# The chain of a first layer's output and feed-forward: the bias joined to the residual, quantising from centred rows, scaled fp32 weights, heads copied first

## The chip, the core and the metric

One core of a Trainium2 chip runs the whole program. The metric is the time of one execution on the device in microseconds (us), taken as the median of several runs. Five engines work at the same time and wait for each other by semaphores: TensorE (PE: matmuls and transposes, PEld: the loading of their stationary operand), VectorE (DVE), ScalarE (ACT), GpSimd (POOL) and SyncE (SP, whose queue issues most transfers). Each engine works through its own instructions in the order in which they are written.

## The reference, cut to what matters

The model has two layers, each of them attention over a context and then a feed-forward part. There are 8 sequences of 56 rows, so 448 rows of 256 numbers. The end of the first layer is this:

```python
x = x + tanh(g_xattn[0]) * (heads @ Wp + bp)          # heads: what the attention gives
n = layernorm(x)                                      # (x - mean) / sqrt(var + 1e-5), by row
s = max|n| / 127                                      # by row
xq = clip(round(n / s)) * s
kq = the same for the weights, by column;  bq = the same for the bias
y = relu(xq @ kq + bq)
x = x + tanh(g_ffn[0]) * quantised(y)                 # again by row, to 127 steps
```

The second layer starts with `layernorm(x)`, projects it to queries, keys and values, and attends over 1500 context rows and the 56 new ones.

## The kernel before, in words

The program has four stages. The first three prepare queries, keys and values of the first layer and run its attention (16 heads, 56 tiles of 128 rows). They end at 1136 us of the profiled span. The fourth stage is the block that the change touches; all of it is written out by hand, engine by engine, and the order on an engine is that of the lines.

**Rows and halves.** The 448 rows lie in SBUF as 112 partitions of 4 rows each (`j` = 0 to 3). The chain works on two halves, `r` = 0 with rows 0 and 1 and `r` = 1 with rows 2 and 3. A half is 112x512 numbers. A half goes through each part in this way: TensorE turns its rows into PSUM (`turn_rows`, L1331), ScalarE copies the turned rows to SBUF (`rows_out`, L1273), TensorE multiplies them by weights (`rows_times`, L1338), VectorE works on the product (`products(k, r)` waits for it). Part 1 is `heads @ Wp`, part 2 the feed-forward product, part 3 the turning for the second layer.

**The front of the block.** VectorE divides the last heads by their sums. SP stores them and loads them back regrouped into `att`; the semaphore `att_loaded` tells when they are there. Meanwhile the feed-forward weights are quantised by column: TensorE turns them (L1350), VectorE copies them out, takes the largest and the scale (L1123 to L1126), spreads the scale over 128 columns (`kb`, L1127), rounds through int16 (L1128) and converts to bf16 (L1129). TensorE multiplies `kb` by an identity to have the scale on every row (L1354, copied to `sf_bc` at L1131), turns two of the four matrices of the second layer (L1367), turns the bf16 weights back (L1363) and turns the other two matrices. VectorE copies the bf16 weights out (`k_int`, L1133), waits for `att_loaded` (L1134), scales `att` (L1137, one instruction for each half) and then quantises the feed-forward bias (L1140 to L1144, into `fbq`). ScalarE waits for the four turned matrices and copies all four to `wT` (L1280). Only then does it come to `rows_out(1, aT, r)`.

**A half of part 1 on VectorE.** Two additions of the bias from PSUM (L1149), one instruction that multiplies by the gate and adds the residual (L1151, into `x1`), the layer norm (two `bn_stats` L110, two `bn_aggr` L114, variance plus epsilon L117, a wait for ScalarE's square root L1267, a reciprocal L119, two subtract-and-multiply L121), then `quantise` (largest L1095, scale L1096, reciprocal L1097, rounding to int16 L1098) and a conversion to bf16 (L1156), which frees TensorE's transposes of this half. Half 1 follows the same way.

**A half of part 2 on VectorE.** Two instructions that scale the product by row and by column (L1160), an addition of the bias for both rows (L1163), then the largest, the scale, the rounding (L1170) and the residual (L1174, into `x2`), and the next layer norm. TensorE's projections of the second layer (L1381) start when both halves are turned and copied. After them comes the second layer's attention in 4 groups of 2 sequences; its transfers start when a buffer comes free.

Of the kernel before, what the change touches and what calls it, by code (L numbers as in the profile page):

```python
# [7 lines left out]
ALU = mybir.AluOpType  # L8
ACT = mybir.ActivationFunctionType
# [119 lines left out]
def build(nc, x, ctx, g_xattn, g_ffn, Wq, bq, Wkv, bkv, Wp, bp, ffn_k, ffn_b,  # L129
# [9 lines left out]
    with ExitStack() as whole:  # L139
# [826 lines left out]
        with ExitStack() as c:  # L966
# [16 lines left out]
            k_r16, k_rb = (p1_all[:, 1, i * D:(i + 1) * D].bitcast(t).rearrange("p (c d) -> p c d", d=D) for i, t in enumerate((I16, BF16)))  # L983
            k_int = tensor(c, "k_int", [128, 2, D], BF16)
            kst = tensor(c, "kst", [128, 3, 2], F32)
            kb = tensor(c, "kb", [128, 2, 128], F32)
            sf_bc = tensor(c, "sf_bc", [RT, D], F32)
# [40 lines left out]
            names = ("kT_ready4", "k_rb_ready", "k_back_ready", "kb_ready", "sf_ready", "wT_ready", "wT_copied", "gates_ready")  # L1028
            kT_ready, k_rb_ready, k_back_ready, kb_ready, sf_ready, wT_ready, wT_copied, gates_ready = (sem(c, n) for n in names)
# [58 lines left out]
            def _(dve):  # L1088
# [3 lines left out]
                def quantise(z, src, r):  # L1092

                    J = half(r)
                    step(nc.vector.tensor_reduce(z[:, 0, J], src, AX_X, ALU.max, apply_absolute_value=True))  # L1095
                    step(nc.vector.tensor_scalar(z[:, 6, J], z[:, 0, J], 1.0 / 127.0, 1e-30, ALU.mult, ALU.max))  # L1096
                    step(nc.vector.reciprocal(z[:, 7, J], z[:, 6, J]))  # L1097
                    step(nc.vector.tensor_tensor(r16[:, J, :], src, per_row(z[:, 7, J], D), ALU.mult))  # L1098

# [39 lines left out]
                dve.wait_ge(fb_loaded, 48)  # L1139
# [5 lines left out]
                dve.wait_ge(gates_ready, 1)  # L1145
                for r in range(2):
                    J = half(r)
# [116 lines left out]
            def _(act):  # L1264
# [4 lines left out]
                def rows_out(n, dst, r):  # L1269
# [13 lines left out]
                for r in range(2):  # L1283
                    rows_out(1, aT, r)
# [231 lines left out]
```

## Time and profile before

| | us |
|---|---|
| median of three runs | 1308.41 |
| lowest and highest | 1307.46, 1308.86 |
| profiled execution, whole | 1309.71 |
| its span, first to last instruction | 1308.0 |

Over the whole span the engines are busy for these shares: PE 88%, DVE 86%, ACT 72%, POOL 68%. They are averages over stages of which the first layer's attention is the longest. A row of the timeline reads: start, duration, engine, line, operation, what it writes and reads, shapes, how many instructions are merged into it, and in brackets the idle time of that engine just before and what ended it. A matmul of fp32 operands is two records in the trace, a transpose or a bf16 matmul one. A row of the waits tells which line waited for which, the sum, how often and the longest. In a row of a stretch the clock is the granted share of 2.4 GHz: 1.00 is 2.4 GHz and 0.50 is 1.2 GHz, and values between are means over both.

### The profile page before, as it was taken

To read this page: it belongs to the slowest core of one execution; us is meant where nothing else is said; L and a number is where in the kernel's file an instruction comes from. 1 tells how busy PE (TensorE), PEld (TensorE's weight loads), DVE (VectorE), ACT (ScalarE), POOL (GpSimd) and SP (SyncE) were. 2 spreads that over 40 slices of the span, in tenths; PEclk is the share of its full clock that TensorE was granted. 3 is DMA by queue.
4 is the path that set the end of the run, shared out by engine and by line. 5 is a ranking of instruction groups with operands and counts; after the bars stand their busy time and mean duration, and the time that the engine had idled before them with its cause. 6 is when DMAs were issued, how large, how long until landed. Compare 5 with 4: busy or idle time off the path is not lost. (4 is left out here: it accounts for less than half of the span.)

```text
span 1308.0 us, 30735 instructions
## 1 busy us (share of the span) xinstructions
PE 1151.0 (88%) x9967; PEld 695.7 (53%) x9967; DVE 1128.9 (86%) x1976; ACT 941.6 (72%) x1526; POOL 894.8 (68%) x798
## 2 busy tenths in 40 slices
PE   3999999808999999999999999999999999639954
PEld 2888888601555555555555555555555555424532
DVE  3588888889999999999999999999999999273346
ACT  1244444343999999999999999999999999521213
POOL 2054454662899999999999898999888888610100
PEclk8899999956999999999999999999999999868976
DMA  2355655545666666766767776776767655595900
GB/s 89 127 195 191 210 184 207 139 126 172 136 138 115 137 144 119 142 141 123 138 140 126 135 144 132 125 145 132 131 140 133 119 106 113 111 290 157 277 3 14
DMA packets 418864, 184.63 MB, mean 141 GB/s; under 512 B 376275, under 2 KB 405995, under 8 KB 418776
## 3 DMA queue, kind: packets, MB, share of 16 engines
q1 hardware_dynamic: 395736, 152.82, 54.0%
q10 hardware_dynamic: 19584, 18.44, 4.3%
q0 software_dynamic: 3456, 12.29, 3.8%
q8 instruction: 45, 0.74, 0.2%
q14 instruction: 43, 0.35, 0.1%
HBM read 63.04 MB, written 32.35 MB: 73 GB/s over the span
## 5 line engine op out<-in xcount | busy, mean ns | idle before, releaser
L894 ACT ACTIVATE probs<-x_ps,nbias,sq_tile 128x1000 uint8<-128x1000 f32 x672 | 785.8, 1198 | 25.3 <-PE x_ps L826 14.8
L914 DVE TENSOR_REDUCE mx<-m_ps 128x500 f32 (+1 forms) x1344 | 799.0, 668 | 5.0 <-PE m_ps L818 4.7
L798 POOL CAST probsT<-words 125x1024 bf16<-125x1024 uint8 x672 | 673.6, 1041 | 92.3 <-PE o_ps L838 53.5
L818 PE MATMUL m_ps<-keys,q_stat 128*128 128x500 bf16 x1344 | 488.2, 381 | 32.4 <-PEq L643 23.3
L826 PE MATMUL x_ps<-keys,q_stat 128*128 128x500 bf16 x1344 | 399.4, 379 | 18.4 <-ACT probs L894 12.2
L838 PEld LDWEIGHTS o_ps<-v_int,probsT 125*128 125x128 bf16 x5376 | 294.2, 96 | 198.5 <-POOL probsT L798 4.9
L838 PE MATMUL o_ps<-v_int,probsT 125*128 125x32 bf16 x5376 | 321.2, 177 | 4.6 <-POOL probsT L798 4.6
L818 PEld LDWEIGHTS m_ps<-keys,q_stat 128*128 (+1 forms) x1344 | 130.1, 97 | 178.4 <-DVE mx L914 89.7
L421 PE MATMUL kv_ps<-wkv,v_int 128*125 128x256 f32 x768 | 182.6, 381 | 0.0
L421 PEld LDWEIGHTS kv_ps<-wkv,v_int 128*125 128x125 f32 x768 | 136.0, 189 | 23.4 <-issue 0.4
L894 ACT ACTIVATION_READ_ACCUMULATOR probs<-x_ps,nbias,sq_tile (+1 forms) x672 | 144.4, 215 | 0.0
L516 POOL TENSOR_TENSOR v_int<-v_int 128x1000 bf16<-128x1000 f32 x24 | 53.8, 2242 | 105.5 <-DVE v_int L573 91.3
L826 PEld LDWEIGHTS x_ps<-keys,q_stat 128*128 (+1 forms) x1344 | 80.5, 97 | 54.9 <-ACT probs L894 31.2
L521 POOL TENSOR_TENSOR v_f<-v_f,bkv_bc 125x1024 f32<-125x1024 f32 x24 | 56.5, 2356 | 45.8 <-DVE v_int L573 45.8
L468 ACT ACTIVATE v_f<-kv_ps 125x1024 f32 (+1 forms) x24 | 24.6, 1024 | 55.4 <-PE kv_ps L421 55.4
L563 DVE TENSOR_REDUCE ks<-kv_ps 125x64 f32<-125x1024 f32 x24 | 29.4, 1224 | 40.6 <-PE kv_ps L427 21.4
L488 ACT ACTIVATE v_int<-v_int 128x1000 bf16<-128x1000 f32 x24 | 24.9, 1037 | 53.5 <-DVE v_int L579 53.5
L593 DVE TENSOR_REDUCE vmax<-v_f 125x256 f32<-125x1024 f32 x24 | 46.8, 1949 | 2.1 <-POOL v_f L521 2.0
L461 ACT ACTIVATE v_int<-cT_ps 128x1000 f32<-128x1000 f32 x24 | 24.1, 1002 | 26.4 <-issue 19.6
L1301 ACT ACTIVATE p<-bank,bst 120x500 f32<-120x500 f32 (+1 forms) x16 | 9.1, 583 | 41.9 <-DVE bst L1221 41.9
L1080 POOL DMA_DIRECT2D v_int<-in_ctx x12 | 6.4, 543 | 42.8 <-PE bank L1422 34.6
L392 PE MATMUL cT_ps<-identf,v_int 125*128 125x125 f32 x192 | 26.2, 282 | 4.9 <-PEq L189 3.7
(219 smaller groups left out, 790.3 us busy)
## 6 DMA issues: line engine op xcount, KB each, us to landing
kT_split<-v_int ACTq DMA_DIRECT2D x72, 250.0 KB, 3.2
keys<-kT_split SPq DMA_DIRECT2D x240, 75.0 KB, 2.6
v_int<-in_ctx SPq DMA_DIRECT2D x24, 500.0 KB
ctxT<-v_int SPq DMA_DIRECT2D x24, 500.0 KB, 4.3
v_int<-ctxT SPq DMA_DIRECT2D x4, 1500.0 KB, 8.0
keys<-ctxT SPq DMA_DIRECT2D x4, 1500.0 KB, 15.2
v_int<-in_ctx POOLq DMA_DIRECT2D x12, 500.0 KB, 13.1
words<-probs SPq DMA_TRANSPOSE x336, 3.3
```

Source lines behind the costliest of these rows:

```text
L392: m = pe.transpose(xT_ps[:, h, j * KT:(j + 1) * KT], ctx_in[b][:, j, h * 128:(h + 1) * 128], identf[0:KT, 0:KT])
L421: m = pe.matmul(kv_ps[0:KT, 2 * part + j // 2, (j % 2) * D:(j % 2 + 1) * D], ctxT[b][:, h, j * KT:(j + 1) * KT], wkv[:, h, part * D:(part ...
L516: nc.gpsimd.tensor_tensor(k3[b], r1[b], k2[b], ALU.subtract).then_inc(k3_ready, 1)
L521: nc.gpsimd.tensor_tensor(v, v, bkv_bc[:, D:2 * D].unsqueeze(1).to_broadcast([KT, KPC, D]), ALU.add) \
L563: nc.vector.tensor_reduce(ks[:, 0, :], projected, AX_X, ALU.max, apply_absolute_value=True).then_inc(steps2, 1)
L593: nc.vector.tensor_reduce(vmax[:, at:at + 1, :], v_f32[:, n * KPC:(n + 1) * KPC, :].rearrange("p t d -> p d t"), AX_X, ALU.max, apply_abso ...
L798: m = nc.gpsimd.tensor_copy(probsT[0:KT, u % RING, r, :, :], pairs[:, :, :, r])
L818: pe.matmul(m_ps[:, k % MB, 0:CH], q_flat[:, bass.ds(n * 128, 128)], keys[pair % 2][:, k * CH:(k + 1) * CH], start=True, stop=True).then_i ...
L826: m = pe.matmul(x_ps[:, k % XB, 0:CH], q_flat[:, bass.ds(n * 128, 128)], keys[pair % 2][:, k * CH:(k + 1) * CH], start=True, stop=True)
L838: m = pe.matmul(o_ps[:, 0:PP], probsT[0:KT, u % RING, i % 2, k % UC * KPC // 2 + i // 2, :], v_int3[0:KT, k * KPC + i, pair * PP:(pair + 1 ...
L894: nc.scalar.activation(probs[:, at:at + len(ks) * CH // BLK, 0:BLK].rearrange("p (a b) c -> p a b c", a=len(ks)), x_ps[:, k % XB:k % XB + ...
L914: nc.vector.tensor_reduce(mx[:, bass.ds(in_pair(n, pair), 1), k], m_ps[:, k % MB, 0:CH], AX_X, ALU.max).then_inc(max_ready, 1)
```

## The change

Only the fourth stage is changed.

- **Bias and residual.** While VectorE waits in the front, it adds gate times bias to the residual for all 448 rows in one instruction of 112x1024. A half of part 1 then starts with two instructions that multiply the product from PSUM by the gate and add this residual; the two additions and the one gate instruction of before are gone.
- **Quantising from centred rows.** `quantise` and the first use of `norm` give way to `centre_and_quantise`. It subtracts the mean alone, takes the largest of the centred rows, and multiplies by 127 over the largest and adds 1.5 * 2^23 in the same instruction, so that the sum is rounded to a whole number in fp32. These fp32 rows are turned, and ScalarE's copy takes the 1.5 * 2^23 off again. The square root is waited for after that, and serves only the scale of the row that the product is multiplied by.
- **Scaled fp32 weights.** The weights are multiplied by their column's scale before they are turned back, so `kb`, L1354, `sf_bc` and the bf16 conversion go. They are turned, copied and multiplied in fp32. The product of part 2 needs only the row's scale, and its bias is added in the same instruction; L1163 goes.
- **Heads copied first.** ScalarE copies a half of the turned heads before two of the four matrices, each time.
- TensorE waits for the copy of the weights (`k_back_ready`, 2) before the heads.

```diff
-            k_r16, k_rb = (p1_all[:, 1, i * D:(i + 1) * D].bitcast(t).rearrange("p (c d) -> p c d", d=D) for i, t in enumerate((I16, BF16)))
-            k_int = tensor(c, "k_int", [128, 2, D], BF16)
...
+            k_r16 = p1_all[:, 1, 0:D].bitcast(I16).rearrange("p (c d) -> p c d", d=D)
+            k_fq = tensor(c, "k_fq", [128, 2, D], F32)
...
-                def quantise(z, src, r):
+                def centre_and_quantise(src, r):
 
                     J = half(r)
-                    step(nc.vector.tensor_reduce(z[:, 0, J], src, AX_X, ALU.max, apply_absolute_value=True))
-                    step(nc.vector.tensor_scalar(z[:, 6, J], z[:, 0, J], 1.0 / 127.0, 1e-30, ALU.mult, ALU.max))
-                    step(nc.vector.reciprocal(z[:, 7, J], z[:, 6, J]))
-                    step(nc.vector.tensor_tensor(r16[:, J, :], src, per_row(z[:, 7, J], D), ALU.mult))
+                    m, z = mom4[:, 1, J, :], st[:, 1, :, J]
+                    rows = range(2 * r, 2 * r + 2)
+                    for j in rows:
+                        nc.vector.bn_stats(mom4[:, 1, j, 0:6], src[:, j, :]).then_inc(steps4, 1)
+                    wait_two()
+                    for j in rows:
+                        nc.vector.bn_aggr(mom4[:, 1, j, 6:8], mom4[:, 1, j, 0:6]).then_inc(steps4, 1)
+                    wait_two()
+                    nc.vector.tensor_scalar(m[:, :, 8], m[:, :, 7], EPS, None, ALU.add).then_inc(var_ready, 1)
+                    for j in rows:
+                        nc.vector.tensor_scalar(xs[:, j, :], src[:, j, :], mom4[:, 1, j, 6:7], None, ALU.subtract).then_inc(steps4, 1)
+                    wait_two()
+                    step(nc.vector.tensor_reduce(z[:, 0, :], xs[:, J, :], AX_X, ALU.max, apply_absolute_value=True))
+                    step(nc.vector.tensor_scalar(z[:, 5, :], z[:, 0, :], 1.0 / 127.0, 1e-30, ALU.mult, ALU.max))
+                    step(nc.vector.reciprocal(z[:, 7, :], z[:, 5, :]))
+                    for j in rows:
+                        nc.vector.tensor_scalar(xc[:, j, :], xs[:, j, :], st[:, 1, 7, j:j + 1], ROUND, ALU.mult, ALU.add) \
+                            .then_inc(steps4 if j == rows[0] else row_ready, 1)
+                    step.n += 1
+                    dve.wait_ge(std_ready, r + 1)
+                    step(nc.vector.reciprocal(m[:, :, 10], m[:, :, 9]))
+                    step(nc.vector.tensor_tensor(z[:, 6, :], z[:, 5, :], m[:, :, 10], ALU.mult))
...
-                nc.vector.tensor_copy(kb[:, :, :], kst[:, 1, :].unsqueeze(2).to_broadcast([128, 2, 128])).then_inc(kb_ready, 1)
                 step(nc.vector.tensor_tensor(k_r16[:, :, :], kTf[:, :, :], per_row(kst[:, 2, :], D), ALU.mult))
-                nc.vector.tensor_copy(k_rb[:, :, :], k_r16[:, :, :]).then_inc(k_rb_ready, 1)
-                dve.wait_ge(sf_ready, 1)
-                step(nc.vector.tensor_copy(sf_bc[:, :], banks[1][0:RT, 0:D]))
+                nc.vector.tensor_tensor(kTf[:, :, :], k_r16[:, :, :], per_row(kst[:, 1, :], D), ALU.mult).then_inc(k_fqT_ready, 1)
+                dve.wait_ge(fb_loaded, 48)
+                dve.wait_ge(gates_ready, 1)
+                step(nc.vector.scalar_tensor_tensor(out=x_sb[:, :, :], in0=over_rows(bp_bc), scalar=tg[:, 0:1], in1=x_sb[:, :, :],
+                                                    op0=ALU.mult, op1=ALU.add))
                 dve.wait_ge(k_back_ready, 1)
-                step(nc.vector.tensor_copy(k_int[:, :, :], banks[2][:, 0:256].bitcast(BF16).rearrange("p (c n) -> p c n", n=D)))
+                nc.vector.tensor_copy(k_fq[:, :, :], banks[2][:, :].rearrange("p (c n) -> p c n", n=D)).then_inc(k_back_ready, 1)
...
                     for j, p in products(1, r):
-                        nc.vector.tensor_tensor(y[:, j, :], p, bp_bc, ALU.add).then_inc(steps4, 1)
+                        nc.vector.scalar_tensor_tensor(out=x1[:, j, :], in0=p, scalar=tg[:, 0:1], in1=x_sb[:, j, :],
+                                                       op0=ALU.mult, op1=ALU.add).then_inc(steps4, 1)
                     wait_two()
-                    step(nc.vector.scalar_tensor_tensor(out=x1[:, J, :], in0=y[:, J, :], scalar=tg[:, 0:1], in1=x_sb[:, J, :],
-                                                        op0=ALU.mult, op1=ALU.add))
-                    step(norm(1, x1, r))
-                    quantise(st[:, 1, :, :], xs[:, J, :], r)
-                    nc.vector.tensor_copy(rb[:, J, :], r16[:, J, :]).then_inc(row_ready, 1)
+                    centre_and_quantise(x1, r)
...
-                        nc.vector.scalar_tensor_tensor(out=y[:, j, :], in0=p, scalar=st[:, 1, 6, j:j + 1], in1=sf_bc[:, :],
-                                                       op0=ALU.mult, op1=ALU.mult).then_inc(steps4, 1)
+                        nc.vector.scalar_tensor_tensor(out=y[:, j, :], in0=p, scalar=st[:, 1, 6, j:j + 1], in1=fbq[:, :],
+                                                       op0=ALU.mult, op1=ALU.add).then_inc(steps4, 1)
                     wait_two()
-                    step(nc.vector.tensor_tensor(y[:, J, :], y[:, J, :], over_rows(fbq[:, :], 2), ALU.add))
...
-                act.wait_ge(wT_ready, 1)
-                for k in range(4):
-                    nc.scalar.activation(wT[:, k, :, :], banks[4 + k][:, :].rearrange("p (c e) -> p c e", e=D), ACT.Copy) \
-                        .then_inc(wT_copied, 1)
                 for r in range(2):
                     rows_out(1, aT, r)
+                    act.wait_ge(wT_ready, 1)
+                    for k in (2 * r, 2 * r + 1):
+                        nc.scalar.activation(wT[:, k, :, :], banks[4 + k][:, :].rearrange("p (c e) -> p c e", e=D), ACT.Copy) \
+                            .then_inc(wT_copied, 1)
...
-                    rows_out(2, rbT, r)
+                    rows_out(2, q1T, r, -ROUND)
...
-                pe.wait_ge(kb_ready, 1)
-                for f in range(2):
-                    m = pe.matmul(banks[1][0:RT, f * 128:(f + 1) * 128], kb[:, f, 0:RT], identf[:, :], start=True, stop=True)
-                m.then_inc(sf_ready, 1)
...
-                                m = pe.transpose(banks[2][:, at:at + 64].bitcast(BF16), k_rb[:, f, h * 128:(h + 1) * 128], identb[:, :])
+                                m = pe.transpose(banks[2][:, at:at + 128], kTf[:, f, h * 128:(h + 1) * 128], identf[:, :])
...
+                pe.wait_ge(k_back_ready, 2)
                 turn_and_multiply(1, att, aT, wp)
-                turn_and_multiply(2, rb, rbT, k_int)
+                turn_and_multiply(2, xc, q1T, k_fq)
```

`rows_out` has a new argument `shift`, which the activation takes as its bias; it is 0 for the other calls.

## Rows read from the trace of the kernel before

**Rows 1.** Stretches: us, busy PE, PEld, DVE, ACT, POOL, clock, DMA share, GB/s.
```profile
1136.00:1150.50 14.50, 9.61 (x49) 7.77 (x46) 7.54 (x21) 2.71 (x6) 4.89 (x9) 0.63 0.70 224
1150.50:1177.00 26.50, 6.62 (x32) 4.11 (x31) 23.68 (x70) 4.28 (x9) 0.00 (x0) 0.62 1.02 274
1177.00:1188.90 11.90, 9.97 (x20) 4.73 (x20) 1.16 (x2) 2.81 (x4) 1.55 (x3) 0.70 0.67 166
1188.90:1245.00 56.10, 53.60 (x376) 28.54 (x377) 24.04 (x61) 10.78 (x33) 6.17 (x12) 1.00 0.74 220
```

**Rows 2.** Waits from 1130 to 1190: us in total, times, longest.
```profile
DVE y L1149 <- PE bank L1338: 3.8, 1, 3.8
```

**Rows 3.** Order of time, 1136 to 1147: start us, us, what, [idle before].
```profile
1136.71 1.08 PE L1350 MATMUL bank<-identf,wkv 128*128 128x128 f32 x4 [0.56 <-PEq L963]
...
1139.76 0.29 DVE L1127 COPY kb<-kst 128x256 f32<-128x256 f32 x1
...
1141.09 1.91 PE L1367 MATMUL bank<-identf,w_in 128*128 128x128 f32 x8
...
1143.48 0.42 DVE L1133 COPY k_int<-bank 128x512 bf16<-128x512 bf16 x1 [1.72 <-PE bank L1363]
...
1143.94 1.30 DVE L1137 TENSOR_TENSOR att<-att,sv_bc 112x512 f32<-112x512 f32 x2
1144.29 2.06 ACT L1280 ACTIVATE wT<-bank 128x512 f32<-128x512 f32 x4 [7.40 <-PE bank L1367]
...
1144.78 0.57 PE L1331 MATMUL bank<-identf,att 112*128 112x112 f32 x4 [0.53 <-DVE att L1137]
...
1146.22 0.58 ACT L1273 ACTIVATE aT<-bank 128x448 f32<-128x448 f32 x1
...
1146.85 3.52 PE L1338 MATMUL bank<-wkv,aT 128*112 128x256 f32 x8 [1.49 <-ACT aT L1273]
```

**Rows 4.** Two lines alone: count, shortest/median/longest ns, first to last start.
```profile
L1134 DVEq EVENT_SEMAPHORE  x1: 21/21/21, 1143.5 to 1143.5; - x1
...
L1260 DVE SCALAR_TENSOR_TENSOR y<-r,tg,att x1: 1285/1285/1285, 1303.0 to 1303.0; 112x1024 f32<-112x1024 bf16 x1
```

**Rows 5.** Order of time, VectorE, 1150 to 1166.
```profile
1150.51 0.76 DVE L1149 TENSOR_TENSOR y<-bank,bkv_bc 112x256 f32<-112x256 f32 x2 [3.78 <-PE bank L1338]
...
1152.09 0.75 DVE L110 BATCH_NORM_STATS2 mom<-w_in 112x6 f32<-112x256 f32 x2
...
1153.16 0.17 DVE L117 TENSOR_SCALAR mom<-mom 112x2 f32<-112x2 f32 x1
...
1153.80 0.73 DVE L121 TENSOR_SCALAR xs<-w_in,mom 112x256 f32<-112x256 f32 x2
...
1155.77 0.69 DVE L1098 TENSOR_TENSOR r<-xs,st 112x512 int16<-112x512 f32 x1
...
1156.70 0.75 DVE L1149 TENSOR_TENSOR y<-bank,bkv_bc 112x256 f32<-112x256 f32 x2
...
1162.89 0.87 DVE L1160 SCALAR_TENSOR_TENSOR y<-bank,st,sf_bc 112x256 f32<-112x256 f32 x2
...
1163.79 0.69 DVE L1163 TENSOR_TENSOR y<-y,fbq 112x512 f32<-112x512 f32 x1
...
1165.64 0.62 DVE L1170 TENSOR_SCALAR r<-y,st 112x256 int16<-112x256 f32 x2
```

**Rows 6.** Order of time, ScalarE and TensorE, 1151 to 1188.
```profile
1151.36 1.28 ACT L1267 ACT_TABLE_LOAD   x1
...
1153.36 0.21 ACT L1267 ACTIVATE mom<-mom 112x2 f32<-112x2 f32 x1 [0.72 <-DVE mom L117]
...
1158.03 1.10 PE L1338 MATMUL bank<-k_int,rbT 128*112 128x256 bf16 x4 [0.63 <-ACT rbT L1273]
...
1169.98 1.01 PE L1331 MATMUL bank<-identf,xs 112*128 112x112 f32 x4 [4.67 <-DVE xs L121]
...
1178.58 9.03 PE L1381 MATMUL bank<-nT,wT 128*128 128x448 f32 x16 [0.63 <-ACT nT L1273]
```

More of the change, by code:

```diff
@@ L982, in build @@
             kTf = p1_all[:, 0, 0:2 * D].rearrange("p (c d) -> p c d", d=D)
-            k_r16, k_rb = (p1_all[:, 1, i * D:(i + 1) * D].bitcast(t).rearrange("p (c d) -> p c d", d=D) for i, t in enumerate((I16, BF16)))
-            k_int = tensor(c, "k_int", [128, 2, D], BF16)
+            k_r16 = p1_all[:, 1, 0:D].bitcast(I16).rearrange("p (c d) -> p c d", d=D)
+            k_fq = tensor(c, "k_fq", [128, 2, D], F32)
             kst = tensor(c, "kst", [128, 3, 2], F32)
-            kb = tensor(c, "kb", [128, 2, 128], F32)
-            sf_bc = tensor(c, "sf_bc", [RT, D], F32)
             fb16 = tensor(c, "fb16", [RT, D], I16)
@@ L1027, in build @@
             PT_TILES = [range(4 * i, min(4 * i + 4, NK1)) for i in range(4)]
-            names = ("kT_ready4", "k_rb_ready", "k_back_ready", "kb_ready", "sf_ready", "wT_ready", "wT_copied", "gates_ready")
-            kT_ready, k_rb_ready, k_back_ready, kb_ready, sf_ready, wT_ready, wT_copied, gates_ready = (sem(c, n) for n in names)
+            names = ("kT_ready4", "k_fqT_ready", "k_back_ready", "wT_ready", "wT_copied", "gates_ready")
+            kT_ready, k_fqT_ready, k_back_ready, wT_ready, wT_copied, gates_ready = (sem(c, n) for n in names)
             names = ("row_ready", "turned4", "turned4_copied", "prod_ready", "var_ready4", "std_ready4",
@@ L1137, in _ @@
                     nc.vector.tensor_tensor(att[:, J, :], att[:, J, :], over_rows(sv_bc[0:RT, :], 2), ALU.mult).then_inc(row_ready, 1)
-                dve.wait_ge(fb_loaded, 48)
                 step(nc.vector.tensor_reduce(fst[:, 0:1], fb_bc, AX_X, ALU.max, apply_absolute_value=True))
@@ L1144, in _ @@
                 step(nc.vector.tensor_scalar(fbq[:, :], fb16[:, :], fst[:, 1:2], None, ALU.mult))
-                dve.wait_ge(gates_ready, 1)
                 for r in range(2):
-                    J = half(r)
                     for j, p in products(1, r):
-                        nc.vector.tensor_tensor(y[:, j, :], p, bp_bc, ALU.add).then_inc(steps4, 1)
+                        nc.vector.scalar_tensor_tensor(out=x1[:, j, :], in0=p, scalar=tg[:, 0:1], in1=x_sb[:, j, :],
+                                                       op0=ALU.mult, op1=ALU.add).then_inc(steps4, 1)
                     wait_two()
-                    step(nc.vector.scalar_tensor_tensor(out=x1[:, J, :], in0=y[:, J, :], scalar=tg[:, 0:1], in1=x_sb[:, J, :],
-                                                        op0=ALU.mult, op1=ALU.add))
-                    step(norm(1, x1, r))
-                    quantise(st[:, 1, :, :], xs[:, J, :], r)
-                    nc.vector.tensor_copy(rb[:, J, :], r16[:, J, :]).then_inc(row_ready, 1)
+                    centre_and_quantise(x1, r)
                 for r in range(2):
@@ L1267, in root, with rows_out @@
                     nc.scalar.activation(mom4[:, k, half(r), 9], mom4[:, k, half(r), 8], ACT.Sqrt).then_inc(std_ready, 1)
-                def rows_out(n, dst, r):
+                def rows_out(n, dst, r, shift=0.0):
                     act.wait_ge(turned4, 2 * (n - 1) + r + 1)
                     src = banks[r][:, 0:ROWS] if dst.dtype == F32 else banks[r][:, 0:ROWS // 2].bitcast(BF16)
-                    nc.scalar.activation(dst[:, :, r * ROWS // 2:(r + 1) * ROWS // 2], src.rearrange("p (h c) -> p h c", h=2), ACT.Copy) \
+                    nc.scalar.activation(dst[:, :, r * ROWS // 2:(r + 1) * ROWS // 2], src.rearrange("p (h c) -> p h c", h=2), ACT.Copy, bias=shift) \
                         .then_inc(turned4_copied, 1)
@@ L1358, in _ @@
                     if k == 2:
-                        pe.wait_ge(k_rb_ready, 1)
+                        pe.wait_ge(k_fqT_ready, 1)
                         for h in range(2):
                             for f in range(2):
-                                at = (h * D + f * 128) // 2
-                                m = pe.transpose(banks[2][:, at:at + 64].bitcast(BF16), k_rb[:, f, h * 128:(h + 1) * 128], identb[:, :])
+                                at = h * D + f * 128
+                                m = pe.transpose(banks[2][:, at:at + 128], kTf[:, f, h * 128:(h + 1) * 128], identf[:, :])
                         m.then_inc(k_back_ready, 1)
```

## The prediction, written before the changed kernel ran

> **What bounds the kernel now.** I read first the stretches, then the waits, then the timeline of each stretch, since the busy shares of the whole span belong to the attention before 1136 us, which is not touched.
>
> From 1150.5 to 1177 us VectorE is busy for 23.68 of 26.5 us and TensorE for 6.62; from 1188.9 to 1245 it is the other way round, 53.60 of 56.1 for TensorE, all of it at 2.4 GHz [rows 1]. So the stretch from 1150.5 to 1177 is a VectorE chain, and each microsecond taken out of it starts the second layer's projections (L1381, at 1178.58 [rows 6]) a microsecond earlier. What follows is started by those projections, its transfers too (a load waits for a buffer that the scores or the weighted values free), so a shift there is kept to the end.
>
> Ahead of it, VectorE waits 3.8 us for the first product of the heads, from 1146.7 to 1150.51 [rows 2, 5]. There a chain through four engines sets the time: `att` scaled at 1143.94, turned at 1144.78, copied by ScalarE only at 1146.22 because the four copies of L1280 stand ahead of it (1144.29, 2.06 us), multiplied from 1146.85 for 3.52 us [rows 3].
>
> **The front, part by part.** What is added: a second 128x512 multiplication (0.69 us, as L1098 [rows 5]), the gate-times-bias instruction of 112x1024, for which L1260 of the same kind and size gives 1.28 us [rows 4], fp32 transposes for bf16 ones, and an fp32 copy of the weights. What goes: L1127, L1129, L1131 and the multiplication L1354 between the turnings.
>
> Worked through: the rounding, now without L1127 ahead of it, starts at 1139.76 and the scaling follows, each 0.72 from start to start: 1141.2. The eight transposes of L1367 no longer wait for the scale and are done long before (1.91 us after the first four, which end at 1137.8). Four transposes of 128x128 in fp32 cost 1.08 us (L1350): weights back at 1142.35 [rows 3]. VectorE is on the 1.28 us instruction until 1142.5, then copies the weights for about 0.7: 1143.25. `att` is there by 1143.5 at the latest, since the wait for it (L1134) was through then, while VectorE stood just ahead of the copy L1133 [rows 3, 4]. So scaling starts at about 1143.45 instead of 1143.94, and TensorE's remaining eight transposes end at 1144.3, just as `att` is scaled.
>
> The transposes of `att` took 0.57 us; four of the same shape took 1.01 in L1331 later [rows 3, 6]. I take 1.01, because 1143 to 1144 follows a TensorE that now idles for 1.5 us waiting for the scaled weights and that no longer runs L1354; in the front the granted clock is 0.63 in the mean, so mostly 1.2 GHz [rows 1]. Then ScalarE copies at once, 0.58, and the product starts at 1145.95 instead of 1146.85: **0.9 us** earlier. Bounds: 0.3, if the 1.28 us instruction or the weights' way back takes half a microsecond more (VectorE's queue holds `att` behind them); 2.0, if the clock is at 2.4 GHz for the turning and the first of the multiplications.
>
> **A half of part 1, twice.** By starts [rows 5]:
> - From the first L1149 (1150.51) to `bn_stats` (1152.09) were 1.58 us. Two instructions of L1160's kind, which also read PSUM, take 0.90 (1162.89 to 1163.79). Saved 0.68.
> - From L117 (1153.16) to the subtraction (1153.80) were 0.64 us, of which 0.17 is L117; the rest waited for ScalarE and the reciprocal. The subtraction now follows L117 at once. Saved 0.47.
> - From L1098 (1155.77) to the next half (1156.70) were 0.93 us for rounding and conversion. Now two instructions with a pointer scalar and a constant: L1170's pair took 0.62, L121's 0.73 for two pointer scalars; I take 0.65, the nearer. Behind them come the reciprocal and the product of scales, 0.2 each (L117's size): 1.05 together. Lost 0.12, up to 0.3.
> - The two subtractions with one scalar instead of two: nothing to 0.15 saved; I take nothing.
>
> The sum is 1.0 us a half, **2.0** for both, between 1.6 and 2.4.
>
> **A half of part 2, twice.** L1163 goes: 0.69 and its gap, 0.72 [rows 5]. L1160 keeps its form. **1.4 us**, between 1.4 and 1.5.
>
> **What costs nothing while it has cover.** Part 2's product is fp32 now. In bf16 its four multiplications took 1.10 us [rows 6]; four in fp32 of the same shape took 3.52 in the front [rows 3]. The way from VectorE's last rounding to the product is then 0.1 + 1.01 (turning) + 0.65 (copy) + 3.52 + 0.14 (hand-over) = 5.4 us. VectorE's cover on half 0 is its tail of 0.4 and the next half, which by the sums above is 6.19 - 1.0 = 5.2, so 5.6 in all: hidden by 0.2 us only. On half 1 the cover is 0.4 and part 2 of half 0, some 6.3 us (L1160 at 1162.89 to the turning at 1169.98 [rows 5, 6], less the 0.72 below and the hand-over), as long as TensorE is free. If the cover fails by a little, half 0 waits by that little. ScalarE's square root is no longer waited for ahead of the rounding; at its new place the load of its table and two more copies stand ahead of it. From the first product's end: turning 0.6, copying 0.6, two copies of 1.03 together, the table 1.28, the root 0.21 make 3.7 us against the 4.7 after which VectorE asks [rows 3, 6].
>
> That last step is where the Trainium skill speaks against the change: "ScalarE: Activation LUTs", section "What ACT_TABLE_LOAD costs", gives a switch of tables a load of about 1.28 us and then a drain of about 1.38. The load here is 1.28 us, as it says, but the root started 0.72 us after the load, at once when VectorE's variance was there [rows 5, 6], so not the whole drain is seen. By the page the root would come 5.1 us after the product, VectorE would wait 0.4 us once, and the sum would be 3.9 us instead of 4.3.
>
> **Sum.** 0.9 + 2.0 + 1.4 = 4.3 us, between 3.3 and 5.9 by the bounds. The profiled execution took 1309.71 us for a span of 1308.0, so 1305.4 by it. It is 1.3 us above the median of 1308.41, so for the median I forecast **1304.1**.
>
> **The rivals.**
> - *The clock pays as well.* L1381 took 9.03 us for 16 records, and the granted clock of 0.70 over 1177 to 1188.9 puts its rise near 1184.1 [rows 1, 6]: 5.5 us at 1.2 GHz and 3.5 at 2.4. All at 2.4 it would take 6.3. An earlier start may meet the rise after 3 us or so: another 1 to 2.5 us, 1301.6 to 1303.1. For it: TensorE does more work in the stretch before. Against it: it idles between the halves.
> - *The clock takes it back.* L1381 all at 1.2 GHz costs 12.5 us, 3.5 more than now, and leaves 0.8 of the gain: 1307.6; a rise that comes 2 us later costs half of that, 1305.1. For it: L1354 and the dense turning of the front are thinned. Against it: L1381 alone sufficed to raise the clock.
> - *The square root comes late.* After the load's end 0.72 us passed until the root [rows 6]. If ScalarE needed all of it, the root would be there after 4.4 us, or 4.8 with the slow turning, and VectorE would wait 0.1 at most; if it needs twice that, 0.4 to 0.8: 1304.5 to 1304.9. Against it: the root ran 0.03 us after the variance. This is the drain of the page on activation tables in the Trainium skill, as a mechanism here.
> - *Slower: the fp32 product becomes the bound.* Its place is TensorE between VectorE's rounding and L1160. If its way P is longer than 5.6 us, half 0 waits for P - 5.6, and half 1, which TensorE starts only after half 0, for P - 6.3. The gain is gone at 2P - 11.9 = 4.3, or P = 8.1, and at P = 9.5 the time is 1311.2. That needs multiplications of 7.6 us a half, more than twice the 3.52. For it: no row shows these operands, and the reserve is small. Against it: L1338 is of the same shape and type.
> - *It doesn't do what it says* would be a chain in which VectorE still waits for the root: 0.9 us less gain, 1305.0.
>
> **How the numbers follow.** The forecast has 0.62, with the last rival counted in; an early clock 0.12; a late root 0.05; a clock that takes it back 0.15; the fp32 bound 0.06. A measurement of this kernel can tell about 0.2% (2.6 us) from no change. The first three are faster by more: 0.79. The fourth is mostly within: 0.15. The last is slower: 0.06. The range 1301.6 to 1306.3 takes in the first three and the near part of the fourth.
>
> **What would show it.** In the profile after: `att` scaled 0.4 to 0.5 us earlier; the heads' product starting before the last two copies to `wT`; about 5.2 us from one half's first product instruction to the next; no idle VectorE ahead of L1160's successors, or under 0.3 us; part 2 of a half shorter by 0.72. The forecast is wrong if VectorE shows a new wait for TensorE of over 1 us there, if the 112x1024 instruction holds `att`, or if L1381's duration differs from 9.03 by more than 2 us.

## The result, and the profile after

The changed kernel takes 1298.47 us (median of four runs, 1297.67 to 1303.83), the kernel before in the same rounds 1308.47 (1307.46 to 1308.86, four runs): a ratio on record of 0.9944, 95% interval 0.9926 to 0.9961. The quotient of these two medians is 0.9924 (10.0 us), just below that interval; the two repeats below have ratios of 0.9944 and 0.9937. The forecast was 1304.1 with a range from 1301.6 to 1306.3, so the sign was right and the forecast gain too small. The profiled execution of after is its slowest run, 1303.83 us for a span of 1302.1; against the 1309.71 of the profile before that is 5.9 us less. So one part of the miss is to be seen in this profile, and another only in other executions.

The order of time in the profile after: start us, us, what, and in brackets the idle time before.

```profile
1140.87 1.28 DVE L1147 SCALAR_TENSOR_TENSOR x_sb<-bkv_bc,tg,x_sb 112x1024 f32<-112x1024 f32 x1
...
1142.23 0.69 DVE L1150 COPY k_fq<-bank 128x512 f32<-128x512 f32 x1
1142.84 1.28 DVE L1154 TENSOR_TENSOR att<-att,sv_bc 112x512 f32<-112x512 f32 x2
...
1143.66 0.98 PE L1340 MATMUL bank<-identf,att 112*128 112x112 f32 x4
...
1144.68 0.54 ACT L1282 ACTIVATE aT<-bank 128x448 f32<-128x448 f32 x1 [8.01 <-PE bank L1340]
...
1145.28 3.75 PE L1347 MATMUL bank<-wkv,aT 128*112 128x256 f32 x8 [0.63 <-ACT aT L1282]
...
1149.14 0.88 DVE L1163 SCALAR_TENSOR_TENSOR w_in<-bank,tg,x_sb 112x256 f32<-112x256 f32 x2 [3.52 <-PE bank L1347]
...
1151.12 0.17 DVE L1101 TENSOR_SCALAR mom<-mom 112x2 f32<-112x2 f32 x1
...
1151.35 1.28 ACT L1276 ACT_TABLE_LOAD   x1
...
1152.65 0.21 ACT L1276 ACTIVATE mom<-mom 112x2 f32<-112x2 f32 x1
...
1153.49 0.16 DVE L1113 RECIPROCAL mom<-mom 112x2 f32<-112x2 f32 x1
...
1154.18 0.88 DVE L1163 SCALAR_TENSOR_TENSOR w_in<-bank,tg,x_sb 112x256 f32<-112x256 f32 x2 [0.33 <-PE bank L1347]
...
1155.09 0.75 DVE L1096 BATCH_NORM_STATS2 mom<-w_in 112x6 f32<-112x256 f32 x2
...
1156.16 0.17 DVE L1101 TENSOR_SCALAR mom<-mom 112x2 f32<-112x2 f32 x1
1156.24 0.61 DVE L1103 TENSOR_SCALAR xs<-w_in,mom 112x256 f32<-112x256 f32 x2
...
1158.01 0.62 DVE L1109 TENSOR_SCALAR xc<-xs,st 112x256 f32<-112x256 f32 x2
...
1158.93 0.88 DVE L1170 SCALAR_TENSOR_TENSOR y<-bank,st,fbq 112x256 f32<-112x256 f32 x2
...
1165.17 0.87 DVE L1170 SCALAR_TENSOR_TENSOR y<-bank,st,fbq 112x256 f32<-112x256 f32 x2
...
1173.18 8.53 PE L1387 MATMUL bank<-nT,wT 128*128 128x448 f32 x16 [0.63 <-ACT nT L1282]
```

The stretches that answer to the first three of [rows 1], in the same columns:

```profile
1135.80:1149.10 13.30, 10.38 (x43) 8.34 (x40) 8.68 (x20) 1.73 (x4) 4.92 (x9) 0.50 0.63 192
1149.10:1171.60 22.50, 11.43 (x41) 7.43 (x40) 20.18 (x68) 5.26 (x11) 0.00 (x0) 0.65 1.02 285
1171.60:1183.00 11.40, 9.47 (x20) 4.49 (x20) 1.16 (x2) 2.80 (x4) 1.55 (x3) 0.73 1.00 242
```

Each begins and ends at the same events as its fellow of before: 14.50, 26.50 and 11.90 us there [rows 1]. The front is 1.2 us shorter, the VectorE chain 4.0 and the projections' stretch 0.5. In the front TensorE has 1.2 GHz throughout (0.50, against 0.63 before), and the product of the heads still takes 3.75 us. This execution is therefore the changed kernel with the slow clock in the front, where VectorE waits for TensorE.

### The profile page after: what moved, and what is told of

Its sections match the earlier page's. It is cut to its first block and busy times, and to the rows that moved or that the text cites. A ratio compares the mean times of both kernels' runs of the same rounds, so it can differ in the third digit from the quotient of the medians.

```text
span 1302.1 us, 30740 instructions
## 1 busy us (share of the span) xinstructions
PE 1157.8 (89%) x9971; PEld 699.4 (54%) x9971; DVE 1126.5 (87%) x1973; ACT 941.8 (72%) x1526; POOL 895.0 (69%) x798
## 5 line engine op out<-in xcount | busy, mean ns | idle before, releaser
L486 ACT ACTIVATE v_int<-kT_ps 128x1000 bf16<-128x1000 f32 x24 | 24.1, 1003 | 9.9 <-DMA kT_split<-v_int 9.8
```

## The experiments

Sixteen runs on four chips, each set with its own runs of the kernel before. Over the four sets the kernel before took 1303.01 to 1312.58 us (76 runs), while the three runs known at the forecast lay within 1.4 us of each other.

The attention that nothing here aims at ends at other times in each execution (1133.7 to 1136.6 us in the profiles), so the table counts from VectorE's last copy of it (`o_sb`, 1136.19 in before, 1135.97 in after). "Product" is the duration of the heads' first eight records, "half 0" the start of VectorE's first instruction on them, "part 2" that of its first instruction on part 2's product, "scores" TensorE's first scores of the second layer, "end" the span's end; us. The ratio is to the runs of before on the same chip.

| run | product | half 0 | part 2 | projections, us | scores | end | median, ratio (95%) |
|---|---|---|---|---|---|---|---|
| before | 3.52 | 14.32 | 26.70 | 9.03 | 52.77 | 171.81 | |
| after | 3.75 | 13.17 | 22.96 | 8.53 | 47.10 | 166.13 | 1298.47, 0.9944 (0.9926–0.9961) |
| e1_again | 1.98 | 11.17 | 20.66 | 8.20 | 44.46 | 162.60 | 1298.55, 0.9944 (0.9930–0.9958) |
| e9_after_third | 1.98 | 10.94 | 20.43 | 7.90 | 43.94 | 161.78 | 1299.18, 0.9937 (0.9921–0.9953) |
| e2_bf16 | 1.98 | 11.02 | 20.52 | 8.11 | 44.25 | 161.45 | 1297.66, 0.9939 (0.9924–0.9953) |
| e3_before_warm | 3.58 | 14.46 | 26.85 | 6.28 | 49.79 | 171.68 | 1306.15, 0.9995 (0.9983–1.0008) |
| e4_after_warm | 3.75 | 13.18 | 22.68 | 6.28 | 44.16 | 161.78 | 1296.84, 0.9928 (0.9912–0.9944) |
| e5_before_hold | 1.91 | 11.15 | 23.52 | 6.28 | 46.45 | 164.49 | 1300.74, 0.9950 (0.9932–0.9967) |
| e6_after_hold | 1.98 | 10.83 | 20.33 | 6.28 | 41.82 | 158.95 | 1295.39, 0.9906 (0.9887–0.9925) |
| e11_before_front | 1.98 | 11.14 | 23.52 | 9.29 | 49.86 | 169.05 | 1304.26, 0.9969 (0.9957–0.9980) |
| e12_after_front | 1.98 | 10.81 | 20.30 | 8.42 | 44.33 | 161.49 | 1298.43, 0.9939 (0.9921–0.9957) |
| e7_heads_last | 3.75 | 14.31 | 23.81 | 8.15 | 47.57 | 165.47 | 1300.26, 0.9936 (0.9911–0.9959) |
| e10_heads_last_again | 1.98 | 11.25 | 20.76 | 7.67 | 44.02 | 161.72 | 1299.53, 0.9944 (0.9923–0.9964) |
| e8_vector_only | 3.60 | 14.51 | 24.02 | 8.79 | 49.87 | 167.50 | 1303.61, 0.9968 (0.9954–0.9982) |
| e13_weights_only | 3.76 | 14.32 | 26.70 | 8.33 | 50.63 | 168.79 | 1305.15, 0.9980 (0.9966–0.9993) |
| e15_weights_look | 2.97 | 13.52 | 25.90 | 8.90 | 50.38 | 169.72 | 1306.42, one run |
| e14_heads_first_only | 1.98 | 11.97 | 24.62 | 8.86 | 50.53 | 167.89 | 1304.53, 0.9979 (0.9968–0.9990) |
| e16_heads_first_look | 1.98 | 11.97 | 24.62 | 8.59 | 50.26 | 167.43 | 1304.63, one run |

### The changed kernel, twice more

> The changed kernel again. Measured so far: 1303.83 us in the profiled execution (mean granted clock 0.942) and 1297.67 to 1298.68 in three others (0.948 to 0.950), against 1309.71 profiled and 1307.46 to 1308.86 before. Theory A (clock): the chain gives about 5.5 us, and the further 4 to 5 us of the three executions are stretches of TensorE at 2.4 instead of 1.2 GHz; executions fall into two groups near 1298 and 1304, each with its clock, and a profile of the lower group shows the 16 records of the second layer's projections in 6.3 to 7.5 us instead of 8.53. Theory B (transfers): the further gain is a shorter wait for the last group's context rows (2.2 us in the profile); the groups then differ in that wait and not in the clock.

> The changed kernel once more, beside the next three on the same chip, since chips differ (before: 1305.93 and 1307.34 us in two sets). Both theories: 7 to 7.7 us faster than before. Its profile shows the first product of the heads ready 13.2 us after the last copy of the first layer's attention (clock 1.2 GHz) or 11.2 (2.4 GHz), as in two profiles each so far.

By their ratios both gain what the first measurement gained (7.4 and 9.1 us between the medians of their sets), but their profiles are others: `half 0` comes 3.2 and 3.4 us earlier than before, not 1.15. The front of e1_again, in order of time:

```profile
1142.06 1.28 DVE L1154 TENSOR_TENSOR att<-att,sv_bc 112x512 f32<-112x512 f32 x2
...
1143.68 0.54 ACT L1282 ACTIVATE aT<-bank 128x448 f32<-128x448 f32 x1 [7.78 <-PE bank L1340]
...
1144.28 1.98 PE L1347 MATMUL bank<-wkv,aT 128*112 128x256 f32 x8 [0.63 <-ACT aT L1282]
...
1146.37 0.88 DVE L1163 SCALAR_TENSOR_TENSOR w_in<-bank,tg,x_sb 112x256 f32<-112x256 f32 x2 [1.52 <-PE bank L1347]
...
1151.11 0.88 DVE L1163 SCALAR_TENSOR_TENSOR w_in<-bank,tg,x_sb 112x256 f32<-112x256 f32 x2
```

The same eight records take 1.98 us here and 3.75 in the first profile. Here the granted clock was at 2.4 GHz from 1143.3 us, ahead of the product; there it was at 1.2 GHz until 1153.9. From the last copy `att` is scaled after 6.86 us (before: 7.75, [rows 3]), `aT` copied after 8.48 (10.03) and the product read after 11.17 (14.32): 0.9 us from VectorE, 0.7 from ScalarE's order and the turning, 1.6 from the product itself.

Theory A had the right cause, the clock, and the wrong place: the projections took 8.20 us and not 6.3 to 7.5. Theory B is out, as the wait for the last group's rows is 2.26 us here and 2.21 in the first profile. Behind that wait, though, is a second place where the clock differs. From the last group's first multiplication to the out-projection (the 16 records on `wT` and `aT`) e1_again takes 7.53 us at a granted clock of 1.00, the first profile 9.00 at 0.83 and before 9.22 at 0.81:

```profile
1236.25 0.39 PE L1428 MATMUL bank<-q_stat,p1T 125*56 125x256 f32 x1 [2.26 <-DMA y<-in_ctx]
...
1243.78 3.71 PE L1347 MATMUL bank<-wT,aT 128*112 128x256 f32 x16 [0.55 <-DVE aT L1213]
```

How common the faster clock is can only be guessed from the mean over the whole span, which does not tell the stages apart. Of the 16 executions of the changed kernel three have 0.942 or 0.943 and take 1301.43 to 1303.83 us, among them the first profile; thirteen have 0.946 to 0.950 and take 1296.53 to 1300.15, among them the profiles of e1_again and e9_after_third.

### The product of part 2 in bf16

```diff
-            k_fq = tensor(c, "k_fq", [128, 2, D], F32)
+            k_fq = tensor(c, "k_fq", [128, 2, D], BF16)
...
-                turn_and_multiply(2, xc, q1T, k_fq)
+                turn_and_multiply(2, xc, rbT, k_fq)
```

> The changed kernel with the feed-forward product in bf16: the scaled weights and the whole numbers are rounded to bf16 where they are copied out of PSUM, all else as in the change (the weights lose digits). Theory A1 (the denser fp32 product keeps the clock up): 2 to 4 us slower than the changed kernel, 1300.5 to 1302.5, with a lower mean clock. Theory A2 (only the earlier start matters, the product is hidden): within 1 us of the changed kernel, 1297.5 to 1299.5. Theory B (transfers): as A2.

The first four bf16 multiplications took 0.65 us for the 1.98 of eight fp32 records, and nothing moved: `part 2` starts at 20.52 and 20.66, and the ratios lie within each other's intervals. The line of e2_bf16:

```profile
1151.01 0.65 PE L1347 MATMUL bank<-k_fq,rbT 128*112 128x256 bf16 x4 [0.63 <-ACT rbT L1282]
```

So Theory A1 is out, and the slower fp32 product is hidden, as the forecast had it.

### The clock at the projections alone

Twelve multiplications into a bank that nobody reads, between the two last turnings of the layer norm, in either kernel:

```diff
+                    if r == 0:
+                        pe.wait_ge(wT_copied, 4)
+                        for _ in range(12):
+                            pe.matmul(banks[7][:, :], w8[:, 0:128], w8[:, 0:512], start=True, stop=True)
```

> The kernel before with twelve idle bf16 multiplications of 128x512 on TensorE, into an unused PSUM bank, between the two turnings ahead of the second layer's projections, where TensorE stood idle for 5.9 us. Theory A: the projections run at 2.4 GHz from near their start, 6.3 to 7 us instead of 9.03, and the kernel gains 2 to 3 us: 1305.5 to 1306.5. Theory B: the clock is not what the time hangs on, within 0.7 us of before: 1307.8 to 1309.2.

> The changed kernel with the same twelve idle multiplications at the same place. Theory A: if the executions near 1298 already have the projections at 2.4 GHz, these stay near 1298 (1297 to 1299) and none lies near 1304; if not, 1295.5 to 1296.5. Theory B: as the changed kernel, split or not.

The projections then ran at 2.4 GHz in both (6.28 us), so the clock there can be had. In before it is worth nothing that can be told (ratio 0.9995): Theory B. Its 1306.15 us lies in the range of Theory A, but this set's runs of before have a median of 1305.93. In the profile the scores start 3.0 us earlier and the end comes 0.1 us earlier. Where it went is the last group; its first multiplication and the out-projection, in e3_before_warm and in before:

```profile
1241.32 0.65 PE L1426 MATMUL bank<-q_stat,p1T 125*56 125x256 f32 x1 [2.78 <-DMA y<-in_ctx]
...
1251.84 3.71 PE L1338 MATMUL bank<-wT,aT 128*112 128x256 f32 x16 [0.55 <-DVE aT L1204]
```

```profile
1244.96 0.39 PE L1422 MATMUL bank<-q_stat,p1T 125*56 125x256 f32 x1 [1.71 <-DMA y<-in_ctx]
...
1254.18 3.71 PE L1338 MATMUL bank<-wT,aT 128*112 128x256 f32 x16 [0.55 <-DVE aT L1204]
```

The transfer of these rows is issued 3.0 us earlier than in before, but lands 15.6 us after its issue instead of 14.5; TensorE waits 1.1 us longer for it. From there to the out-projection takes 10.5 us instead of 9.2, more of it at 1.2 GHz (granted clock 0.71 and 0.81). In after the same edit gave 1.7 us between the medians, between the two forecasts of e4, though the intervals overlap.

### TensorE kept busy, so that the clock is the same in both

Multiplications of this kind in TensorE's waits, from the end of the attention to the projections and ahead of the last group (e5, e6), or in the front alone (e11, e12), their number fitted to each wait. Ahead of some of them TensorE also waits until the bank that they write is free. The core of it:

```diff
+                def idle(n, bank):
+                    for _ in range(n):
+                        pe.matmul(banks[bank][:, :], w8[:, 0:128], w8[:, 0:512], start=True, stop=True)
```

> The kernel before, with idle bf16 multiplications of 128x512 on TensorE in its waits from the end of the first layer's attention to the second layer's projections and ahead of the last attention group, sized to three quarters of each wait at 2.4 GHz, so that the granted clock stays up there. They change no other instruction. Measured so far without them: 1305.93 us (17 executions from 1303.01 to 1310.33). Theory A (chain and clock): 1299.5 to 1302.5, since the first product of the heads takes 2.0 instead of 3.5 us and the projections 6.3 instead of 9.0. Theory A2 (the clock has no share in the difference of the two kernels): the time may fall, but by as much as in the changed kernel.

> The changed kernel with the same idle multiplications, sized to its own waits. Measured so far without them: 1298.55 us (10 executions from 1296.53 to 1303.83). Theory A: the clock has a share of 2 to 2.5 us in the 7.3 us between the two kernels, so with the clock held in both the difference is what the chain alone gives, 4.5 to 5.5 us (0.6 in the front, 2.9 in the halves of part 1, 1.4 in part 2): 1294.5 to 1297. Theory A2 (no share): the two differ by 7 us or more as without them.

> The kernel before with idle multiplications only in the front (end of the attention, ahead of the weights' scale, ahead of the first product of the heads), so that the front runs at 2.4 GHz and all behind it as before. Theory A: the first product is ready 11.2 us after the last copy of the attention instead of 14.3 to 14.5, and the kernel is 2.3 to 3.3 us faster than before. Rival (the front's gain is lost behind it, in the projections' clock or the wait for the last group's rows): under 1.5 us faster.

> The changed kernel with the same idle multiplications in its front. Theory A: the first product is ready after 10.9 us; since about half of the executions of the changed kernel already have 11.2 and the others 13.2, the gain is 0.8 to 1.5 us, and the difference to the kernel before with the same idle multiplications is 4.6 to 5.6 us, as with the clock held everywhere (5.35). Rival (the front has no share in the 2 us beyond the chain): the difference is 7 us or more.

With 2.4 GHz granted throughout these stages, the two kernels differ by 0.32 us at `half 0`, by 3.19 at `part 2`, by 4.63 at the scores and by 5.5 at the end; the medians differ by 5.35, as Theory A asked (4.5 to 5.5). That is what the change is worth with the clock alike. The times alone do not separate it from the 0.56 to 0.63% without idle multiplications: by the ratios it is 0.44%, an estimate from both intervals is 0.18 to 0.70%. The stages do: `half 0` differs by 0.32 us here and by 1.15 to 3.4 between before and the three profiles of the changed kernel. e11_before_front is the other half of the argument: the kernel before, with idle multiplications in its front alone and a granted clock of 1.00 there, has `half 0` at 11.14 and gains 0.31% (0.20 to 0.43), 4.0 us between the medians and so more than the 2.3 to 3.3 forecast. For the changed kernel no gain can be told (e12_after_front beside e9_after_third, same set: 1298.43 and 1299.18); in two of its three profiles it had that clock by itself. With the front held in both, the medians differ by 5.83 us and the ratios by 0.30%, so how far the difference shrinks is known only roughly.

### ScalarE's four copies ahead of the heads again

In the changed kernel, ScalarE's order as before:

```diff
+                act.wait_ge(wT_ready, 1)
+                for k in range(4):
...
-                    act.wait_ge(wT_ready, 1)
-                    for k in (2 * r, 2 * r + 1):
```

> The changed kernel with one part undone: ScalarE copies all four matrices ahead of the heads, as before. Theory A (heads first also keeps TensorE's waits short, so that the clock can be up for the first product): 1 to 3 us slower than the changed kernel, 1299.5 to 1301.5, and the first product in 3.5 us or more in the profile. Rival (heads first is worth the waiting of ScalarE alone, at most 0.85 us): 1298.5 to 1299.4.

> The changed kernel with ScalarE's four matrix copies ahead of the heads again. Last time 7.1 us faster than before, which is no difference to the changed kernel's 7.3, but in another set. Theory A: 1 to 2.5 us slower than the changed kernel of this set, and the first product 14.3 us after the last copy of the attention. Rival: heads first is worth under 0.7 us, since the front's later start is made up behind it.

The first of these runs gave Theory A what it asked, 1300.26 us and a product of 3.75; but this set's runs of before are slower too (1307.34), and by the ratios nothing is lost (0.9936 beside 0.9944). The second has the changed kernel in its own set: 0.35 us slower and `half 0` at 11.25, so Theory A missed and the rival held. The same kernel, in two profiles, has the product at either clock. e7_heads_last and e10_heads_last_again:

```profile
1145.28 3.75 PE L1348 MATMUL bank<-wkv,aT 128*112 128x256 f32 x8 [1.77 <-ACT aT L1282]
```

```profile
1145.25 1.98 PE L1348 MATMUL bank<-wkv,aT 128*112 128x256 f32 x8 [0.94 <-ACT aT L1282]
```

So in the changed kernel the order of ScalarE's copies is not needed for the faster clock.

### One part at a time in the kernel before

The parts are those of the change, each alone, with the lines of the diff above that belong to it: the joined bias with `centre_and_quantise` (e8); the scaled fp32 weights with L1163 gone (e13, e15); ScalarE's order (e14, e16). A line or two of each, in this order:

```diff
-                    quantise(st[:, 1, :, :], xs[:, J, :], r)
+                    centre_and_quantise(x1, r)
...
-                    step(nc.vector.tensor_tensor(y[:, J, :], y[:, J, :], over_rows(fbq[:, :], 2), ALU.add))
-                turn_and_multiply(2, rb, rbT, k_int)
+                turn_and_multiply(2, rb, q1T, k_fq)
...
-                for k in range(4):
+                    for k in (2 * r, 2 * r + 1):
```

> The kernel before with VectorE's part of the change alone: bias joined to the residual and quantising from centred rows; the whole numbers are turned in fp32 and copied out in bf16, and weights, their scale on every row, the bias instruction of part 2 and ScalarE's order stay as before. From the changed kernel's profile a half of part 1 takes 4.75 us instead of 6.19. Theory A: 2.9 us faster than before, 1302.5 to 1303.7, with a half of 4.75 us in the profile. The sum of the prediction (1.0 a half): 1303.6 to 1304.3, with halves of 5.2 us. Rival (VectorE's gain is lost in a wait for TensorE's product): 1305 to 1306.

> The kernel before with the scaled fp32 weights alone (with the bias of part 2 in the product's instruction); VectorE's halves of part 1 and ScalarE's order as before. Theory W (this edit lets the clock be up in the front): 2.5 to 4.5 us faster than before in this set, 1.4 from part 2 and 3 from the front in half of the executions or more; the profile has the first product either near 14.3 us after the last copy of the attention or near 11.3. Theory H (the heads copied first do): 1.2 to 2 us faster, and 14.3 us.

> A second profile of the scaled weights alone. Theory W: the first product near 11.3 or near 14.3 us, and 11.3 in one of the two profiles at least. Theory H: 14.3.

> The kernel before with ScalarE's order alone changed: heads first. Theory W: 0 to 1.2 us faster than before, the first product 13.3 to 13.6 us after the last copy of the attention. Theory H: 1.5 to 3 us faster, and 11.2 to 12 us in a part of the profiles.

> A second profile of the heads first alone. Theory W: 13.3 to 13.6 us. Theory H: 11.2 to 12 us in one of the two.

The profile of e8 has halves of part 1 of 4.75 us, 1.44 less than before each, and nothing from the front (0.32%): Theory A. The scores come 2.90 us earlier; that the end comes 4.31 earlier is for the most part the last group, 7.53 us at 2.4 GHz instead of 9.22. e13 takes 0.72 from each half of part 2 (0.20%). ScalarE's order alone, forecast as a share of 0.9 us, gives 2.35 us at `half 0` in both profiles and 0.21%. Of these 0.27 go again: with two copies of the matrices ahead of the table's load, VectorE waits 0.54 us for the root in half 0 (L119) instead of 0.27. So Theory H held for ScalarE's order, and Theory W for neither edit: the weights alone never had `half 0` near 11.3 us (14.32 and 13.52), and their 2.4 us between the medians lie between the two theories. The product with ScalarE's order alone and that of e13_weights_only:

```profile
1145.66 1.98 PE L1338 MATMUL bank<-wkv,aT 128*112 128x256 f32 x8 [0.63 <-ACT aT L1273]
```

```profile
1145.87 3.76 PE L1333 MATMUL bank<-wkv,aT 128*112 128x256 f32 x8 [1.75 <-ACT aT L1267]
```

Of the fronts with ScalarE's old order and no idle multiplications in them (before, e3, e7, e8, e10, e13, e15), one of seven has the product at 1.98 us; of those with the new order (after, e1, e2, e4, e9, e14, e16) five of seven have. So few profiles suggest a share of the order and do not show it. The three parts alone add up to 0.73%, with intervals of about 0.13 each; the whole gives 0.56 to 0.63%, so no part works against another by an amount that these runs could tell.

## Why the prediction was right in direction and short in size

**The step that failed is the front**, as the prediction put it: "I take 1.01, because 1143 to 1144 follows a TensorE that now idles for 1.5 us" and "the product starts at 1145.95 instead of 1146.85: **0.9 us** earlier", bounded by 2.0 for a clock "at 2.4 GHz for the turning and the first of the multiplications". In the first profile after that came about: turning 0.98 us, product at 1.2 GHz and started 1.35 us earlier, but 0.23 longer, 1.15 us gained. In e1_again and e9_after_third the whole product ran at 2.4 GHz and the front gave 3.2 and 3.4 us. The prediction carried the product's 3.52 us [rows 3] over unchanged; the second half's eight records, which take 1.98 us at 2.4 GHz, would have given the missing bound: 3.52 - 1.98 = 1.54 us beside the earlier start. The mean of 0.63 in the front, read as "mostly 1.2 GHz", held both levels: 1.00 over the first turning of `att` (1144.78 to 1145.35) and 0.56 from 1147.2 to 1150.4, in the product. With 2.4 GHz in both kernels the front is worth 0.32 us and not 0.9. The rival "the clock pays as well" had the right cause and the wrong place: at the projections, where it looked, 0.5 to 1.1 us were won. None of the prediction's own signs of being wrong came up; the clock of the front's product is not among them.

**The halves of part 1** were forecast at 1.0 each and gave 1.44 (6.19 [rows 5], now 1154.18 to 1158.93, 4.75; the 0.33 of waiting stood only ahead of this one). By steps, forecast and measured:

| step | forecast | measured |
|---|---|---|
| two instructions on PSUM for three | 0.68 | 0.67 (1154.18 to 1155.09) |
| no wait for the root | 0.47 | 0.56 (1156.16 to 1156.24) |
| subtraction to rounding | 0 to 0.15 | 0.20 (1.97 before, 1.77) |
| rounding, reciprocal and product of scales | -0.12 | +0.01 (1158.01 to 1158.93) |

The first was right to 0.01 us. The second and the fourth fail alike: the forecast put an instruction behind its predecessor's end where, with no result to wait for, it starts earlier (L1103 0.08 us after the start of the 0.17 us L1101). The front shows it too: `att` is scaled 0.61 us after the start of the 0.69 us copy of `k_fq`, where the forecast had about 0.9, and so is 0.4 us earlier than forecast. The third is the pair with one scalar: 0.61 us, with the next instruction 0.64 after its start, for 0.73 and 0.84 before.

**Part 2** was right: 1158.93 to 1165.17 is 6.24, 0.71 less than before, 1.42 for both against 1.4.

**What was to cost nothing** did: no second half of part 2 waits for TensorE, and e2_bf16 closes it. The one new wait is the 0.33 us ahead of half 1 of part 1, where the slow clock meets the shorter half; in e1_again it is not there. The rival "the fp32 product becomes the bound" is out.

**The square root** is not late. VectorE's variance was ready 0.06 us ahead of the table's load, which took 1.28 us, and the root started 0.02 us after the load's end and was done 0.63 us ahead of L1113. The Trainium skill, "ScalarE: Activation LUTs", section "What ACT_TABLE_LOAD costs", adds a drain of about 1.38 us to the load for every switch of tables and does not say on which side of it; the prediction put it behind. No such gap stands here, neither between load and root (0.02 us) nor between ScalarE's copies of `wT` and the load (0.02), and the measurement decides.

**"A shift there is kept to the end"** fell with e3_before_warm, where 3.0 us at the scores became 0.1. The transfers did start earlier by the whole shift, but what followed them did not. In the other runs the shift arrives or grows: after 5.67 us at the scores and 5.68 at the end, e1_again 8.31 and 9.21, e9_after_third 8.83 and 10.03. The growth is a second term at which the prediction put nothing: the last group's multiplications take 7.5 us at 2.4 GHz in e1_again and e9_after_third for 9.2 before, less 0.4 to 0.6 us that the shift loses ahead of them.

So the sum, forecast and measured: front 0.9 against 1.15 or 3.2 to 3.4, part 1 2.0 against 2.88, part 2 1.4 against 1.42, projections 0 against 0.5 to 1.1. At 1.2 GHz in the front that is 6.0 us, at 2.4 GHz 8.3 to 8.8; the profiles give 5.67 (with the 0.33 of waiting) and 8.3 to 8.8 at the scores. At the end they give 5.7, 9.2 and 10.0; between the medians of their sets are 10.0, 7.4 and 9.1 us, and by the ratios 0.56 to 0.63% or 7.3 to 8.2 us. **Left open:** why one and the same kernel meets the faster clock in one execution and misses it in the next; and which of the two parts, ScalarE's order or the weights without L1354, lets the changed kernel meet it, as each can be undone or done alone without a clear answer; and how often the kernel before has 2.4 GHz in its last group, since it was profiled without an edit only once.

The lowest ratio of all is that of e6_after_hold: 0.9906 (0.9887 to 0.9925), its interval below those of after and e1_again, though not wholly below that of e9_after_third (from 0.9921).

## What to carry to other kernels

Where TensorE is waited for in a stretch whose mean clock lies between the levels, price its instructions at both, from rows of the same shape, and make the range from both: the changed kernel, which saves 1 us of waiting, had the product at 1.98 or 3.75 us, and the kernel before at 3.52. An instruction of VectorE that needs nothing from its predecessor started before that one's end here (0.08 us after the start of one of 0.17, 0.61 after one of 0.69); chains are summed from start to start, not from durations and gaps. A gain far ahead of a transfer's wait is worth only what that wait and the clock behind it leave of it (0.1 of 3.0 us in e3_before_warm), so look at the last group's loads before booking it.

## What had not been expected of the hardware

- Between 1135.7 and 1143.3 us of e1_again TensorE did nothing but turn, at 1.2 GHz and with 1.7 us of idle time in between, and then the clock rose, ahead of the first multiplication. In after the same turnings were done, and it stayed at 1.2 GHz until 1153.9.
- Multiplications whose result nobody reads can gain time: 0.5% in before (e5), where the waits of TensorE were filled, 0.31% in the front alone (e11), and nothing that can be told (e3) where only the projections were served.
- A kernel of this length moves by several us between executions without an edit: the changed one from 1296.53 to 1303.83 in 16 runs, and its front alone by 2.2 us between two profiles. The clock is not all of it: one of e12_after_front took 1303.23 us at a mean granted clock of 0.951, the others 1298.10 to 1300.72 at 0.949 to 0.952.
